# Second buffers and reordered waits in the feed-forward phase of an 8-core transformer layer

### What is the reference?

```python
xn = _layernorm(x, axis=-1)                       # x: (4, 4096, 2048) f32
x = x + attn(xn, Wq, Wk, Wv, Wo) + ffn(xn, gate_w, up_w, down_w, gate_s, up_s, down_s)

def ffn(x, gate_w, up_w, down_w, gate_s, up_s, down_s):   # HIDDEN 2048, INTER 5632
    xf = x.reshape(b * s, h)
    g = einsum('th,ih->ti', xf, gate_w) * gate_s
    u = einsum('th,ih->ti', xf, up_w) * up_s
    hdn = silu(g) * u
    return (einsum('ti,hi->th', hdn, down_w) * down_s).reshape(b, s, -1)
```

### Which lines change?

Stage 1: two sets of statistics; the statistics of chunk c+1 are emitted between tiles 1 and 2 of chunk c; the normalization of a tile waits for the cast of the tile before, where it waited for its last copy; the two transpose banks have a wait each. Stage 2: `pg` and `pu` get two buffers each, and a matmul group waits for the activation that read the same buffer two slices ago. Stage 3: `pd` gets two buffers, and its matmuls wait for the activation two slices ago and for the end of stage 2, no more for the last copy out of `ptf`. Tile shapes, transfers and counts of matmuls, activations and copies stay.

```diff
-                stats = ln_stats(f1, "f", c_junk)
+                stats2 = [ln_stats(f1, "fs0", c_junk), ln_stats(f1, "fs1", c_junk)]
...
+                xn_ve_f = [ve.n]
+                ptr_ve1 = [ve.n, ve.n]
+                sdone = [None, None]
+
+                def f1_load(c):
...
+                    return ldw
+
+                def f1_tile(c, t):
+                    cb = c % 2
+                    stats = stats2[cb]
+                    E("scalar", lambda e, t=t, cb=cb, stats=stats: e.activation(
+                        xn_t[:], xch[:, cb, t, :], AF.Identity,
+                        bias=stats["nb"][:, t:t + 1], scale=stats["rstd"][:, t:t + 1]),
+                      waits=[sdone[cb], (ve, xn_ve_f[0]), (ac, ac.n)], inc=(ac, 1))
+                    E("vector", lambda e: e.tensor_copy(xnb_t[:], xn_t[:]),
+                      waits=[(ac, ac.n), (pe, last_tr[0])], inc=(ve, 1))
+                    xn_ve_f[0] = ve.n
+                    rdy = (ve, ve.n)
+                    emit_tr16(xnb_t,
...
+                              ptr, rdy, t, ptr_ve1)
+                    last_tr[0] = pe.n
+
+                ldw0 = f1_load(0)
+                sdone[0] = emit_ln(xch[:, 0, :, :], stats2[0], ldw0)
+                for c in range(4):
+                    cb = c % 2
+                    if c + 1 < 4:
+                        ldw1 = f1_load(c + 1)
+                    f1_tile(c, 0)
+                    f1_tile(c, 1)
+                    if c + 1 < 4:
+                        sdone[(c + 1) % 2] = emit_ln(xch[:, (c + 1) % 2, :, :],
+                                                     stats2[(c + 1) % 2], ldw1)
+                    f1_tile(c, 2)
+                    f1_tile(c, 3)
                     xch_done[cb] = (ve.n, ac.n)
...
-                    pg = ps(f"f_pg_h{half}", [128, HT], F32, f2)
-                    pu = ps(f"f_pu_h{half}", [128, HT], F32, f2)
+                    pg = ps(f"f_pg_h{half}", [128, 2, HT], F32, f2)
+                    pu = ps(f"f_pu_h{half}", [128, 2, HT], F32, f2)
...
+                    silu_ac = [ac.n, ac.n]
+                    iden_ac = [ac.n, ac.n]
...
-                          waits=wready + [(ac, ac.n)] + (fence if i == 0 else []), inc=(pe, 1))
+                          waits=wready + [(ac, silu_ac[bi])] + (fence if i < 2 else []), inc=(pe, 1))
...
-                          waits=[(ac, ac.n)], inc=(pe, 1))
+                          waits=[(ac, iden_ac[bi])], inc=(pe, 1))
...
+                        silu_ac[bi] = ac.n
...
+                        iden_ac[bi] = ac.n
...
-                    pd = ps(f"f_pd_h{half}", [128, HT], F32, f3)
+                    pd = ps(f"f_pd_h{half}", [128, 2, HT], F32, f3)
...
+                    HDOK = (ve, ve.n)
+                    fft_ac = [ac.n, ac.n]
...
-                          waits=wready + [(ac, ac.n), (ve, ve.n)], inc=(pe, 1))
+                          waits=wready + [(ac, fft_ac[bi]), HDOK], inc=(pe, 1))
...
+                        fft_ac[bi] = ac.n
```

More of the change, by code:

```diff
@@ L225, in phase_f @@
                 last_tr = [pe.n]
-                for c in range(4):
+                xn_ve_f = [ve.n]
+                ptr_ve1 = [ve.n, ve.n]
+                sdone = [None, None]
+                def f1_load(c):
                     cb = c % 2
@@ L233, in phase_f @@
                              (s_const, CONST_DONE)], inc=(s_x[cb], 16))
[L235 to L247, removed]
@@ L249, in phase_f @@
-                    emit_ln(xch[:, cb, :, :], stats, ldw, tile_fn)
+                    return ldw
[11 more added lines that the diff above has]
+                    emit_tr16(xnb_t,
+                              lambda g, c=c, t=t: xnT[:, g * 8:(g + 1) * 8,
+                                                      c * 512 + t * 128: c * 512 + (t + 1) * 128],
+                              ptr, rdy, t, ptr_ve1)
+                    last_tr[0] = pe.n
@@ L277, in do_half @@
                         E("tensor", lambda e, bi=bi, half=half: [
-                            e.matmul(pg[:, tc * 512:(tc + 1) * 512], gwb[bi][:, dt, :],
+                            e.matmul(pg[:, bi, tc * 512:(tc + 1) * 512], gwb[bi][:, dt, :],
                                      xnT[:, dt, half * HT + tc * 512: half * HT + (tc + 1) * 512],
@@ L281, in do_half @@
                             for dt in range(NDT) for tc in range(2)][-1],
-                          waits=wready + [(ac, ac.n)] + (fence if i == 0 else []), inc=(pe, 1))
+                          waits=wready + [(ac, silu_ac[bi])] + (fence if i < 2 else []), inc=(pe, 1))
                         E("tensor", lambda e, bi=bi, half=half: [
-                            e.matmul(pu[:, tc * 512:(tc + 1) * 512], uwb[bi][:, dt, :],
+                            e.matmul(pu[:, bi, tc * 512:(tc + 1) * 512], uwb[bi][:, dt, :],
                                      xnT[:, dt, half * HT + tc * 512: half * HT + (tc + 1) * 512],
@@ L287, in do_half @@
                             for dt in range(NDT) for tc in range(2)][-1],
-                          waits=[(ac, ac.n)], inc=(pe, 1))
+                          waits=[(ac, iden_ac[bi])], inc=(pe, 1))
                         wpe[bi] = pe.n
                         pemm = pe.n
-                        E("scalar", lambda e, i=i: e.activation(sg[:], pg[:], AF.Silu,
-                                                                scale=c_gs[:, i:i + 1]),
+                        E("scalar", lambda e, i=i, bi=bi: e.activation(sg[:], pg[:, bi, :], AF.Silu,
+                                                                       scale=c_gs[:, i:i + 1]),
                           waits=[(pe, pemm - 1), (ve, ve.n), (ac, ac.n)], inc=(ac, 1))
-                        E("scalar", lambda e, i=i: e.activation(su[:], pu[:], AF.Identity,
-                                                                scale=c_us[:, i:i + 1]),
+                        silu_ac[bi] = ac.n
+                        E("scalar", lambda e, i=i, bi=bi: e.activation(su[:], pu[:, bi, :], AF.Identity,
+                                                                       scale=c_us[:, i:i + 1]),
                           waits=[(pe, pemm), (ve, ve.n), (ac, ac.n)], inc=(ac, 1))
+                        iden_ac[bi] = ac.n
                         E("vector", lambda e, i=i: e.tensor_mul(hdnT[:, i, :], sg[:], su[:]),
@@ L314, in do_half @@
                         E("tensor", lambda e, bi=bi: [
-                            e.matmul(pd[:, tc * 512:(tc + 1) * 512], dwb[bi][:, it, :],
+                            e.matmul(pd[:, bi, tc * 512:(tc + 1) * 512], dwb[bi][:, it, :],
                                      hdnT[:, it, tc * 512:(tc + 1) * 512],
@@ L318, in do_half @@
                             for it in range(NIT) for tc in range(2)][-1],
-                          waits=wready + [(ac, ac.n), (ve, ve.n)], inc=(pe, 1))
+                          waits=wready + [(ac, fft_ac[bi]), HDOK], inc=(pe, 1))
                         dpe[bi] = pe.n
-                        E("scalar", lambda e, h=h: e.activation(fft[:], pd[:], AF.Identity,
-                                                                scale=c_ds[:, h:h + 1]),
+                        E("scalar", lambda e, h=h, bi=bi: e.activation(fft[:], pd[:, bi, :], AF.Identity,
+                                                                       scale=c_ds[:, h:h + 1]),
                           waits=[(pe, pe.n)], inc=(ac, 1))
+                        fft_ac[bi] = ac.n
                         FOK = (ac, ac.n)
```

### Where does the old version spend its time?

The page is one execution under the profiler, slowest core; times in us unless marked ns, Lnnn a source line. Parts: engine busy times, 40 slices in busy tenths (PEclk is TensorE's granted clock), DMA queues, the critical chain, the costliest instruction groups (busy, mean ns, idle before and its releaser), DMA issues.

```text
span 6052.8 us, 54463 instructions; the slowest of 8 cores (6020.9 to 6052.8 us)
## 1 busy us (share of the span) xinstructions
PE 3911.8 (65%) x18728; PEld 1764.4 (29%) x18728; DVE 1677.2 (28%) x2621; ACT 1637.5 (27%) x1375; POOL 303.0 (5%) x276
## 2 busy tenths in 40 slices
PE   1599987879999788424454024445788889932059
PEld 1233433333334333113233013333222222211024
DVE  4100000000000000245555455555422211144433
ACT  3111110001111000143433232221555656622141
POOL 0111110001111100000000000000000000000000
PEclk9999998889999888666777567778999999955579
DMA  3577766757767676421110721111000000000555
GB/s 113 46 68 68 70 59 70 76 66 70 68 66 68 60 79 78 104 90 61 47 49 32 188 73 44 43 44 47 14 10 7 8 6 6 5 0 0 152 183 221
DMA packets 793288, 387.59 MB, mean 64 GB/s; under 512 B 551488, under 2 KB 777152, under 8 KB 778688
## 3 DMA queue, kind: packets, MB, share of 16 engines
q0 software_dynamic: 548608, 161.50, 25.9%
q1 hardware_dynamic: 244416, 222.61, 12.4%
HBM read 480.53 MB, written 41.94 MB: 86 GB/s over the span
## 4 chain that ended last, share of the span: by engine, by line
PE 55%; DVE 19%; ACT 12%; DMA 8%; issue 6%; DVEq 1%; ACTq 0%; SPq 0%; POOLq 0%; POOL 0%
PE f_pd_h L315 11%; PE f_pg_h L278 10%; PE f_pu_h L284 10%; PE e_po L883 4%; PE c_pse L709 3%; PE c_ppv L713 3%; ACT c_pp L767 2%; PE c_psc L758 2%; DMA wo_wb<-wo_t 2%; PE c_psc L756 2%; PE b_pkv L527 2%; PE c_pse L711 2%; PE c_ppv L715 2%; DVE b_mx L165 2%; DVE b_sm L136 2%
## 5 line engine op out<-in xcount | busy, mean ns | idle before, releaser
L767 ACT ACTIVATE c_pp<-c_psc 128x1024 bf16<-128x1024 f32 x640 | 654.9, 1024 | 580.0 <-PE c_psc L758 580.0
L315 PE MATMUL f_pd_h<-hdnT,f_dw_h 128*128 128x512 bf16 x2816 | 684.8, 409 | 84.9 <-DMA f_dw_h<-dw_t 56.6
L278 PE MATMUL f_pg_h<-xnT,f_gw_h 128*128 128x512 bf16 x2816 | 626.2, 381 | 161.6 <-ACT f_su_h L294 127.7
L284 PE MATMUL f_pu_h<-xnT,f_uw_h 128*128 128x512 bf16 x2816 | 622.1, 379 | 0.0
L624 PE MATMUL b_pq<-b_xqT,qtern 128*128 128x256 bf16 x2048 | 271.0, 292 | 266.7 <-DVE b_qrot L633 258.1
L776 DVE TENSOR_TENSOR c_pp<-c_pp,cmask 128x512 bf16<-128x512 bf16 x512 | 217.6, 425 | 796.0 <-ACT c_pp L767 766.9
L297 DVE TENSOR_TENSOR hdnT<-f_sg_h,f_su_h 128x1024 bf16<-128x1024 bf16 x88 | 60.9, 692 | 1337.3 <-ACT f_su_h L294 1337.3
L315 PEld LDWEIGHTS f_pd_h<-hdnT,f_dw_h 128*128 128x128 bf16 x2816 | 290.3, 104 | 474.3 <-issue 190.9
L278 PEld LDWEIGHTS f_pg_h<-xnT,f_gw_h 128*128 128x128 bf16 x2816 | 270.3, 98 | 517.0 <-issue 207.8
L284 PEld LDWEIGHTS f_pu_h<-xnT,f_uw_h 128*128 128x128 bf16 x2816 | 275.6, 98 | 332.2
L505 PE MATMUL b_pkv<-b_xqT,ktern 128*128 128x256 bf16 x1024 | 177.3, 355 | 288.2 <-DVE b_krot L514 271.3
(11 more groups left out here) (163 smaller groups left out, 3843.3 us busy)
## 6 DMA issues: line engine op xcount, KB each, us to landing
f_gw_h<-gw_t POOLq DMA_DIRECT2D x88, 512.0 KB, 10.0
f_uw_h<-uw_t POOLq DMA_DIRECT2D x88, 512.0 KB, 11.7
f_dw_h<-dw_t POOLq DMA_DIRECT2D x32, 1408.0 KB, 18.2
b_xch<-x_kv SPq DMA_DIRECT2D x16, 2048.0 KB, 7.7
wq_wb<-wq_t SPq DMA_DIRECT2D x32, 1024.0 KB, 6.4
wo_wb<-wo_t SPq DMA_DIRECT2D x32, 1024.0 KB, 6.6
f_xch<-x_q SPq DMA_DIRECT2D x4, 4096.0 KB, 16.6
ffn_scr<-f_ffs_h SPq DMA_DIRECT2D x32, 512.0 KB, 11.3
```

Of the source, the lines that this page charges most:

```text
L278: e.matmul(pg[:, tc * 512:(tc + 1) * 512], gwb[bi][:, dt, :], xnT[:, dt, half * HT + tc * 512: half * HT + (tc + 1) * 512], start=(dt == 0 ...
L284: e.matmul(pu[:, tc * 512:(tc + 1) * 512], uwb[bi][:, dt, :], xnT[:, dt, half * HT + tc * 512: half * HT + (tc + 1) * 512], start=(dt == 0 ...
L315: e.matmul(pd[:, tc * 512:(tc + 1) * 512], dwb[bi][:, it, :], hdnT[:, it, tc * 512:(tc + 1) * 512], start=(it == 0), stop=(it == NIT - 1))
L767: E("scalar", lambda e, k0=k0, sbk=sbk: e.activation(pp[:, (k0 % 8):(k0 % 8) + 2, :].rearrange("p a b -> p (a b)"), psc[sbk][:], AF.Exp, s ...
```

### How long did it take before?

| what | us |
|---|---|
| time, median of 2 runs | 6223.94 (6099.01 and 6348.87) |
| the profiled execution's own time | 6054.34 |
| its span, slowest core (core 3) | 6052.8 |
| stage 1, up to the first gate matmul | 0 to 213.32 |
| stage 2, first half of the tokens | 213.32 to 897 |
| stage 3, first half of the tokens | 926.70 to 1351 |
| load of one 4 MB chunk of `x_q`, median, issue to landing | 16.6 |
| TensorE busy in the span | 3911.8 (65%) |
| granted TensorE clock, all of the span | 0.847 of full speed |
| granted TensorE clock from 400 to 600 us (stage 2) | 1.00 |
| granted TensorE clock from 1000 to 1100 us (stage 3) | 0.88 |

### Did it help?

The kernel now needs 4.1% less time.

The changed kernel is faster by 4.1%: 5816.55 us median of 11 runs against 6181.13 us of 10, and the ratio of undisturbed runs is 0.9589 (95% interval 0.9536 to 0.9641). The ratio differs from that of the medians because it leaves out runs in which the cores of one die show a lower clock and a longer span than the others. The profiled executions took 6054.34 us before (span 6052.8) and 5797.98 after (span 5796.4, core 4), 256 us less.

A forecast was written before the change was run, and what follows sets the result against it. TensorE was taken to set the pace of stages 2 and 3, idle with one buffer per accumulator. Gains of 85 + 30 + 10 + 30 = 155 us from about 6,085 gave 5,930 us, 8 times in 10 between 5,850 and 6,050.

The forecast's parts named there:

- one buffer per accumulator: Stages 2 and 3: TensorE idles after each slice until ScalarE empties `pu`, 127.7 us in 86 slices; second buffers remove it.
- a period near 14.5 us, set by the loads: Stage 2: with the wait gone, weight loads set the slice period by turns; gain 85 us of the 127.7.
- 14.2 against 14.0: Stage 2: up load lands 14.2 us after the last matmul of slice i; TensorE wants it at 14.0.
- landing time of 12.7 us: Stage 2: median time from issue to landing of the up weight load for slice i+2.
- 14.0 us of matmuls per slice: Stage 2: matmul time left per slice, about 14.0 us, once the second buffers take the wait away.
- 18.9 us in 20 slices, so 30 us: Stage 3: the wait for the last copy goes, giving 30 us in all 32 slices.
- 10 us for the clock: Stage 3: the shorter gap may also lift the granted clock of 0.88, counted as 10 us.
- Stage 1, 30 us: Normalizing the next tile under the transposes and separate banks cut waits; part comes back through earlier statistics, leaving 30 us.
- 15.1 us that the prediction took from the separate banks: Stage 1: waits removed by giving the transposes separate banks, 15.1 us, before part comes back.
- The way to end slower: Stage 2: late weights leave gaps and lower the clock, 150 us, time near 6,160; slower by over 2% 0.04.

### Why was the prediction right in direction, and too small in two terms?

The forecast was a gain of 155 us of about 6,085, a time of 5,930 us and a range from 5,850 to 6,050. The measured ratio is 0.9589 (0.9536 to 0.9641): of the 6223.94 us that stood as the time before, this makes 5968 us, inside the range. That it lies inside is luck: 6223.94 is the median of two runs, 6099.01 and 6348.87, and the forecast started from 6,085. The median of the runs after, 5816.55 us, is 33 us under the lower end of the range. The profiled executions differ by 256 us, so the sum was about 100 us short: 56 in the gate and up stage, 28 in the down stage, 17 in the rest.

**The main cause of the measured outcome** is one wait in the gate and up stage (stage 2). The gate matmuls of a slice waited for the newest activation that ScalarE had been given, the one that empties the up accumulator, though they write the gate accumulator, which the SiLU had emptied 7 us earlier. TensorE stood idle about 1.5 us in 86 of 88 slices, 127.7 us in all. With that wait made exact and nothing else changed, and still one buffer per accumulator, the kernel before fell from 6054.34 to 5924.64 us in the profiled execution. With the second buffers in place and the old wait put back, the changed kernel rose from 5797.98 to 5943.5 us, and the wait of 126.8 us in 86 slices was there again. With exact waits and one buffer for each of the three accumulators, the ratio to the kernel before was 0.9587, against 0.9589 for the change as made. So the second buffers carry nothing; the prediction, which put the wait down to "one buffer per accumulator" and its end to the second buffers, had the right wait and the wrong remedy. The Trainium skill, "TensorE: Matmul & The Clock Gate", section "HAM oscillation — how this bites in real kernels", tells of another kernel in which second accumulator buffers gave no further gain; these runs agree, with 0.9587 without them and 0.9589 with them.

**Stage 2, "a period near 14.5 us, set by the loads": the step that failed.** It expected the weight loads to take the wait's place, with an up load landing 14.2 us after a slice's matmuls where TensorE would want it at 14.0, and gave the stage 85 us; it gave 141, from about 15.5 to 13.8 us a slice. Three things were wrong. The first is the working: with two weight buffers by turns, 14.2 against 14.0 holds up every second slice by 0.2 us, so these terms make a period of 14.1, not 14.5. (The 14.2 itself counts from 508.60 us, where ScalarE starts; the up group, which starts at 501.32 and lasts 7.07, ends at 508.39, which makes it 14.4 and the period 14.2.) The second is the landing time of 12.7 us: it was read from the slowest core in one half of the tokens, and it held for that core in that half alone. The landing times (minimum, median, maximum) of the up loads on that core before the change, 232 to 800 us and then 1400 to 1780 us:

```profile
DMA to landing us min/median/max: 11.7/12.9/14.7
...
DMA to landing us min/median/max: 8.3/8.7/10.9
```

In the first stretch the seven other cores had medians of 8.7 to 10.8 us. After the change the slowest core shows 8.6 us at a higher rate of loads, which leaves 3.4 us to spare, and the loads hold its TensorE only at the start of each half, 31.4 us in two waits; on the other seven cores they make 2 to 5 waits, 24.6 to 33.7 us in all. The third is the 14.0 us of matmuls per slice: a group lasts 7.07 us, but where the next one follows at once it starts 6.91 us after it, and gate group follows gate group by 13.81 us. So a gap of 1.47 us cost 1.6 us a slice.

**Stage 3, "18.9 us in 20 slices, so 30 us", and 10 us for the clock: right in kind, the clock term too small.** The stage gave 68 us. TensorE's idle time in it fell by 27 us, near the 30; its busy time fell by 42 us, because the granted clock rose from 0.89 to 0.94. With the old wait for the last copy put back alone, the stage was again at 422.2 us a half and 0.89, 74 us on the whole run, though the wait itself was 28.3 us. With the transposes moved behind the next slice's matmuls, which leaves no idle time, the clock was 0.99 and the half took 321.4 us. The mean lies between the two levels of 1.2 and 2.4 GHz, because the matmuls behind the idle pieces begin at the lower one: over the first 2 us of a slice's 88 matmuls the granted clock was 0.50 in all 32 slices before, and 1.00 in 6 of them after. The Trainium skill, "TensorE: Matmul & The Clock Gate", section "A second HAM failure mode: psum-queue depth-cycling", says that many short idle spells between matmul groups make the clock go back and forth though the median matmul looks full-speed; the trace agrees: the median matmul of this stage is 379 ns before and after, the longest 634, and the granted clock goes between 0.50 and 1.00 within a slice.

**Stage 1, 30 us: near, 33 measured.** VectorE's wait for the normalized tile fell from 38.8 to 7.9 us, and its wait for the transposes from 42.2 to 24.6, which the prediction had not counted; the statistics, which now stand ahead of half of the tiles, wait 40.7 us for loads where they waited 23.6. In the kernel before:

```profile
DVE xnT L202 <- PE f_ptr L198: 42.2, 32, 1.5
...
DVE f_sm L136 <- DMA f_xch<-x_q: 23.6, 1, 23.6
```

That is 30.9 + 17.6 − 17.1 = 31.4 us of VectorE's time. The 15.1 us that the prediction took from the separate banks were TensorE's wait for the copies; it went too, but does not add to these. No run changed this stage alone, so which of its edits gave the 33 us is not shown.

**The gaps between the stages** fell from 69 to 59 us, which the prediction had not counted.

**The way to end slower** was late weights that leave gaps and lower the clock in stage 2. It did not come: the clock was 1.00 there. In small it was seen elsewhere: in the kernel before with the waits of that stage made exact, loads came late by 2.94 and 4.41 us in two slices, the clock behind them was 0.50, and that half took 10.6 us longer than the other.

### What carries over to other kernels?

When each engine counts its progress on one semaphore, a wait for "the newest count" waits for everything that engine was given; record the count of the instruction that really reads the buffer before paying for a second one. Where the granted clock of a stage is below 1.00, a removed gap between matmul groups can be worth more than its length (here 74 us for a wait of 28.3), and a little more elsewhere (1.6 us for 1.47). Before a landing time sets a term, read it on several cores and in more than one stretch.

### What did the runs show of the hardware that was not expected?

Before the change, the same 512 KB loads at the same period of 15.4 us landed in a median of 12.9 us in one half on one core, in 8.7 us in its other half, and in 8.7 to 10.8 us on the other cores in the same stretch as the 12.9; the reason was not tried. And the clock went with how the idle time is spread: one gap of 1.47 us every 15.4 us left it at 1.00, single gaps of 2.94 and 4.41 us brought it to 0.50; three pieces of about 1.5, 1.0 and 0.9 us around short transposes, every 26 us, lowered the stage's mean to 0.89; two pieces, to 0.94; none, 0.99. The drop is not the same in every slice: with two pieces, 6 of 32 slices began at 1.00 and the others at 0.50 to 0.63.
